# Running sums by scans or by matmuls, and joined pairs of maxima in all units or in the class units alone

### What does this kernel compute?

```python
xn = layernorm(x)                       # x: (4, 2048, 256)
# causal part
q, k = split(xn @ W_attn.T)             # 16 heads of 16 channels
att = softmax(where(tril, q @ k.T * D ** -0.5, -inf))
Id = softmax(eye(T) * 1e4)              # the identity
MC = softmax(tril * 1e4)                # row t: 1 / (t + 1) for the keys up to t
y1 = (beta * att + alpha * Id - gamma * MC) @ xn
# class part: the first 5 tokens are "reg", every other one is in class pos or neg
q, k, v = split(xn @ W_qkv)
sim = mean over heads of (g_info / |g_info|) . (q / |q|)    # per token
pos = (sim - min) / (max - min) > 0.9
# a token attends to the reg keys and to the keys of its own class;
# the reg queries take the mean of both classes
y2 = class_attention(q, k, v, pos) @ W_proj + b_proj
out = x + y1 + y2
```

### What does the change do?

In `prepare` the order of transfers, projections and VectorE's work is another one. The normalisation of `g_info` (`qg`) and the similarity weights come before the statistics of the later tokens. The running sums were scans on VectorE over the turned tokens, transposed back by TensorE; now they are matmuls of the tokens with a triangle of ones (`up_to`), with the sums of the tiles ahead added by a second matmul. The low halves of three weights are made by GpSimd. Of the buffers of values only the column of ones is set. In `attend_plan` the joins begin with unit 8, the first class unit, and not with unit 2.

```diff
@@ -61,7 +61,7 @@
 JOIN_OF_ITEMS = 7
-JOINED_FROM = 2
+JOINED_FROM = 2 * GPB
 JOIN_RING = 2
@@ -88,7 +88,7 @@
 _at = 0
-for _name, _n in (("ident", P), ("tiles_ahead", 2 * (OWN + 32)), ("groups", 32), ("ident_halves", 2 * P), ("mask_max", 2 * P),
+for _name, _n in (("ident", P), ("tiles_ahead", 2 * (OWN + 32)), ("groups", 32), ("up_to", P), ("ident_halves", 2 * P), ("mask_max", 2 * P),
                   ("mask_exp", 2 * P), ("head_ones", 128), ("mean_heads", 2 * H), ("qr_rows", 2),
@@ -262,8 +262,8 @@
     means = [("mean", pp) for pp in range(OWN // 2)]
-    jobs = [("w_mean",)] + [("q", blk, m) for blk in range(4 * EARLY_FOURS) for m in range(KC)]
-    jobs += turns((0, 1)) + [("w_norm", x) for x in range(3)] + turns((2, 3)) + SPLITS[:FIRST] + means
+    jobs = [("w_mean",)] + [("q", blk, m) for blk in range(3) for m in range(KC)] + [("w_norm", x) for x in range(3)]
+    jobs += turns(range(KBLOCKS)) + [("q", 3, m) for m in range(KC)] + SPLITS[:FIRST] + means
     number = {job: n for n, job in enumerate(jobs)}
@@ -304,7 +302,7 @@
         dots, norms = o_ps[:, :], score[:, SRING - 1, :]
-        ahead_sums, begin_sums = slots[:, 0, 0:C], slots[:, 0, C:C + KC * OWN]
+        ahead_sums = slots[:, 0, 0:C]
 
@@ -354,17 +351,15 @@
             own(0)
+            own(1)
             tokens(1)
-            own(1)
-            sp.dma_start(bias[:, :], ins["b_proj"].partition_broadcast(P)).then_inc(bias_in, 16)
             own(2)
+            own(3)
             tokens(2)
-            own(3)
             sp.dma_start(raw_a, ins["w_attn"]).then_inc(weights_in[0], 16)
+            sp.dma_start(raw_f[:, :, C:3 * C], ins["w_qkv"][:, :, C:3 * C]).then_inc(weights_in[1], 16)
+            sp.dma_start(const["shapes"][:, :], ins["shapes"]).then_inc(shapes_in, 16)
             tokens(3)
-            sp.dma_start(const["shapes"][:, :], ins["shapes"]).then_inc(shapes_in, 16)
-            sp.dma_start(raw_f[:, :, C:3 * C], ins["w_qkv"][:, :, C:3 * C]).then_inc(weights_in[1], 16)
-            sp.dma_start(qg[:, :], ins["guide"].partition_broadcast(P)).then_inc(guide_in, 16)
             for name in ("alpha", "beta", "gamma"):
@@ -403,7 +398,7 @@
             pe.wait_ge(centred, 1)
-            for blk in range(4 * EARLY_FOURS):
+            def project(blk):
                 pe.wait_ge(xb_in[blk], 16)
@@ -411,9 +406,9 @@
                     mm.then_inc(made, 1)
-            pe.wait_ge(shapes_in, 16)
-            turn(0)
-            turn(1)
+
+            for blk in range(3):
+                project(blk)
             pe.wait_ge(ones_set, 1)
@@ -423,8 +418,10 @@
                 mm.then_inc(made, 1)
-            turn(2)
-            turn(3)
+            pe.wait_ge(shapes_in, 16)
+            for tb in range(KBLOCKS):
+                turn(tb)
+            project(3)
 
@@ -432,33 +429,31 @@
             mm.then_inc(ahead_made, 1)
+            pe.wait_ge(centred, 2)
+            similarity_dots(nc, dots, similar, 0).then_inc(dots_done, 1)
             pe.wait_ge(squared, 8)
             similarity_norms(nc, norms, const, square, 0).then_inc(norms_done, 1)
+            pe.wait_ge(turned_low, KC * KBLOCKS)
             pe.wait_ge(weights_split, 2)
-            for s, job in enumerate(SPLITS[:FIRST]):
+            for job in SPLITS[:FIRST]:
                 out = begin(job)
-                if job[3] == 0:
-                    pe.wait_ge(free[number["turn", KC - 1, KBLOCKS - 1] % BANKS], number["turn", KC - 1, KBLOCKS - 1] // BANKS + 1)
                 project_tokens(nc, const, xn_t, similar, job, out).then_inc(made, 1)
-                if s == 0:
-                    pe.wait_ge(ahead_copied, 1)
-                    for k in range(KC):
-                        mm = nc.tensor.matmul(begin_sums[:, k * OWN:(k + 1) * OWN], parts_ahead[:, k * P:(k + 1) * P],
-                                              shape_const(const, "groups")[:, 0:OWN], start=True, stop=True)
-                    mm.then_inc(begin_made, 1)
-            pe.wait_ge(centred, 2)
-            similarity_dots(nc, dots, similar, 0).then_inc(dots_done, 1)
+
+            pe.wait_ge(ahead_copied, 1)
             for pp in range(OWN // 2):
                 out = begin(("mean", pp))
-                pe.wait_ge(running_made, 2 * pp + 2)
                 for p in (2 * pp, 2 * pp + 1):
-                    for c in range(KC):
-                        at = p % 2 * C + c * P
-                        mm = nc.tensor.transpose(out[:, at:at + P], running[:, p, c * P:(c + 1) * P], ident)
+                    sums = out[:, p % 2 * C:(p % 2 + 1) * C]
+                    nc.tensor.matmul(sums, shape_const(const, "up_to"), xn[:, 2 * p, :], start=True, stop=False)
+                    mm = nc.tensor.matmul(sums, shape_const(const, "groups")[:, p:p + 1].broadcast_to([P, P]),
+                                          parts_ahead[:, :], start=False, stop=True)
                 mm.then_inc(made, 1)
...
         def _(act):
+            nc.scalar.dma_start(qg[:, :], ins["guide"].partition_broadcast(P)).then_inc(guide_in, 16)
+            nc.scalar.dma_start(bias[:, :], ins["b_proj"].partition_broadcast(P)).then_inc(bias_in, 16)
+
             def square_of(blk, m):
@@ -481,24 +476,26 @@
 
-            for blk in range(3):
+            act.wait_ge(root_asked, 1)
+            nc.scalar.activation(g_inv[:, :], g_n2[:, :], ACT.Sqrt).then_inc(rooted, 1)
+            for blk in range(2):
                 for m in range(KC):
                     square_of(blk, m)
-            square_weights(0)
-            act.wait_ge(root_asked, 1)
+            act.wait_ge(root_asked, 2)
             nc.scalar.activation(rstd[:, :], var[:, :], ACT.Sqrt).then_inc(rooted, 1)
             for m in range(KC):
-                square_of(3, m)
+                square_of(2, m)
+            square_weights(0)
             square_weights(1)
...
             copy_turned(1)
-            act.wait_ge(root_asked, 2)
-            nc.scalar.activation(g_inv[:, :], g_n2[:, :], ACT.Sqrt).then_inc(rooted, 1)
-            copy_turned(2)
-            copy_turned(3)
             act.wait_ge(powers_made, 1)
...
             high_weights(0)
+            copy_turned(2)
+            copy_turned(3)
+            for m in range(KC):
+                square_of(3, m)
             act.wait_ge(norms_done, 1)
@@ -508,14 +505,20 @@
             for x in range(2, 5):
-                high_weights(x)
+                _, raw, of, at = scaled_weights[x]
+                w = raw[:, :, at:at + C]
+                nc.scalar.activation(w, w, ACT.Copy, scale=const["power"][:, of:of + 1]).then_inc(weights_whole, 1)
+            for x in range(2, 5):
+                name, raw, _, at = scaled_weights[x]
+                act.wait_ge(weights_whole, x - 1)
+                nc.scalar.copy(const[name][:, 0, :, at:at + C], raw[:, :, at:at + C]).then_inc(weights_high, 1)
 
...
             nc.gpsimd.memset(const["late"][:, :], 0.0).then_inc(late_set, 1)
-            nc.gpsimd.memset(v_a[:, :, :, :], 1.0).then_inc(values_set, 1)
+            nc.gpsimd.memset(v_a[:, :, :, D:VW], 1.0)
             pool.wait_ge(bias_in, 16)
@@ -538,11 +541,15 @@
             pool.wait_ge(xn_made, KBLOCKS)
-            pool.wait_ge(values_set, 1)
             for t in range(TILES):
                 nc.gpsimd.tensor_copy(v_a[:, t, :, 0:D], xn[:, t, :].rearrange("p (h d) -> p h d", d=D))
+            for x in range(2, 5):
+                name, raw, _, at = scaled_weights[x]
+                pool.wait_ge(weights_high, x + 1)
+                nc.gpsimd.tensor_tensor(const[name][:, 1, :, at:at + C], raw[:, :, at:at + C],
+                                        const[name][:, 0, :, at:at + C], ALU.subtract).then_inc(weights_split, 1)
             pool.wait_ge(weights_split, 5)
-            nc.gpsimd.memset(v_f[:, :, :, :], 1.0)
+            nc.gpsimd.memset(v_f[:, :, :, D:VW], 1.0)
 
@@ -553,6 +560,10 @@
 
+            dve.wait_ge(guide_in, 16)
+            chain.link(nc.vector.tensor_tensor(g_sq[:, :], qg[:, :], qg[:, :], ALU.mult))
+            nc.vector.tensor_reduce(heads_of(g_n2[:, :]), channels_of(g_sq[:, :]), AX.X, ALU.add)\
+              .then_inc(root_asked, 1)
             n = number[("w_mean",)]
@@ -563,16 +574,35 @@
 
-            for t in range(TILES):
-                if t % 4 == 0:
-                    dve.wait_ge(x_in[t // 4], 16)
-                ins_ = nc.vector.bn_stats(stats[:, t, :], xn[:, t, :])
-            chain.link(ins_)
+            def statistics(fours):
+                dve.wait_ge(x_in[fours], 16)
+                for t in range(4 * fours, 4 * fours + 4):
+                    ins_ = nc.vector.bn_stats(stats[:, t, :], xn[:, t, :])
+                return ins_
+
+            dve.wait_ge(rooted, 1)
+            chain.link(nc.vector.reciprocal(g_inv[:, :], g_inv[:, :]))
+            refine_rsqrt(nc.vector, chain, g_inv[:, :], g_n2[:, :], g_t[:, :])
+            chain.link(nc.vector.tensor_tensor(channels_of(qg[:, :]), channels_of(qg[:, :]),
```

(85 more changed lines are left out.)

### What does the profiler show before the change?

The page is one execution under the profiler, slowest core; times in us unless marked ns, Lnnn a source line. Parts: engine busy times, 40 slices in busy tenths (PEclk is TensorE's granted clock), DMA queues, the critical chain, the costliest instruction groups (busy, mean ns, idle before and its releaser), DMA issues.

```text
span 706.6 us, 13133 instructions; the slowest of 8 cores (700.8 to 706.6 us)
## 1 busy us (share of the span) xinstructions
PE 656.0 (93%) x4962; PEld 209.0 (30%) x4962; DVE 562.2 (80%) x1304; ACT 518.1 (73%) x631; POOL 98.3 (14%) x128
## 2 busy tenths in 40 slices
PE   6586599997999999999999999999999999999896
PEld 2252233333532332323322222222322222222223
DVE  2389687767398998999999999899999999999122
ACT  2333124145889889898798898999899889989883
POOL 2630200036603021030000300300003000000000
PEclk9869699999999999999999999999999999999999
DMA  8743822005730300400301200030000000000001
GB/s 168 262 98 89 162 95 118 0 16 126 165 75 1 68 3 1 76 1 2 75 2 32 45 1 2 1 74 1 2 1 2 1 1 1 2 1 1 2 23 38
DMA packets 17702, 32.44 MB, mean 46 GB/s; under 512 B 4712, under 2 KB 12400, under 8 KB 16872
## 3 DMA queue, kind: packets, MB, share of 16 engines
q1 hardware_dynamic: 17160, 30.43, 18.2%
q0 software_dynamic: 480, 1.18, 0.8%
HBM read 22.92 MB, written 7.37 MB: 43 GB/s over the span
## 4 chain that ended last, share of the span: by engine, by line
PE 38%; DVE 9%; ACT 5%; issue 1%; SPq 0%; DMA 0%; ACTq 0%; DVEq 0%
PE o_ps L1666 16%; PE slots L1557 9%; PE score L1632 8%; DVE att_part_max L1877 6%; ACT prob L1782 4%; PE score L1573 1%; DVE sim_tokens L1868 1%; PE slots L1720 1%; PE slots L1734 1%; PE slots L1596 1%; ACT sim_tokens L1767 0%; PE score L1621 0%; DVE att_reg_part L1973 0%; SPq L1469 0%; DMA ops_qt<-att_turned 0%
## 5 line engine op out<-in xcount | busy, mean ns | idle before, releaser
L1782 ACT ACTIVATE prob<-score 128x1024 f32<-128x1024 f32 (+1 forms) x452 | 397.6, 931 | 52.0 <-PE score L1632 37.5
L1877 DVE TENSOR_REDUCE att_part_max<-slots 128x1 f32<-128x512 f32 x522 | 329.2, 684 | 36.5 <-PE slots L1557 32.8
L1557 PE MATMUL slots<-ops_kt,ops_qt 58*128 58x512 f16 (+1 forms) x738 | 193.6, 372 | 5.8 <-DVE att_part_max L1877 2.9
L1632 PE MATMUL score<-ops_qt,ops_kt 60*128 60x512 f16 (+3 forms) x896 | 168.6, 360 | 4.1 <-ACT prob L1782 2.6
L1666 PE MATMUL o_ps<-prob,v_f 128*17 128x512 f32 x1024 | 134.4, 598 | 0.0
L1557 PEld LDWEIGHTS slots<-ops_kt,ops_qt 58*128 58x128 f16 x738 | 52.3, 93 | 145.7 <-DVE att_part_max L1877 94.9
L1632 PEld LDWEIGHTS score<-ops_qt,ops_kt 60*128 60x128 f16 x896 | 43.0, 93 | 133.6 <-ACT prob L1782 105.3
L1666 PE MATMUL o_ps<-prob,v_a 128*17 128x512 f32 (+3 forms) x768 | 80.6, 491 | 0.0
L1874 DVE CUSTOM_DVE_ANT_0 att_unread<-slots,late 128x256 f32<-128x256 f32 (+1 forms) x122 | 63.0, 547 | 14.9 <-PE slots L1557 14.1
L1868 DVE CUSTOM_DVE_ANT_0 sim_tokens<-slots,sim_tokens 128x512 f32<-128x512 f32 x94 | 61.6, 687 | 10.5 <-ACT sim_tokens L1767 7.4
L832 PE MATMUL score<-sim_tokens,w_p 128*128 128x512 f32 x96 | 49.8, 641 | 1.5 <-PEq L268 1.5
(11 more groups left out here) (197 smaller groups left out, 525.0 us busy)
## 6 DMA issues: line engine op xcount, KB each, us to landing
sim_tokens<-in_x_t SPq DMA_DIRECT2D x16, 512.0 KB, 8.0
ops_kt<-k_parts SPq DMA_DIRECT2D x16, 256.0 KB
k_parts<-prob SPq DMA_DIRECT2D x24, 128.0 KB, 2.5
prob<-in_x_own SPq DMA_DIRECT2D x4, 512.0 KB, 13.5
ops_kt<-k_parts SPq DMA_DIRECT2D x16, 128.0 KB
ops_qt<-q_parts SPq DMA_DIRECT2D x16, 128.0 KB
q_parts<-prob SPq DMA_DIRECT2D x12, 128.0 KB, 2.4
k_parts<-ops_kt SPq DMA_DIRECT2D x8, 128.0 KB, 2.4
```

The source lines that it names most:

```text
L1557: nc.tensor.matmul(slots[:, k % SLOTS, 0:w], qt[n % BUFS][rows, a, q0:q0 + P], kt[n % BUFS][rows, a, kb * QB:kb * QB + w], start=True, sto ...
L1632: mm = nc.tensor.matmul(pair[:, par, lo:QB], kt[n % BUFS][rows, a, j * P:(j + 1) * P], qt[n % BUFS][rows, a, i * QB + lo:(i + 1) * QB], st ...
L1782: nc.scalar.activation(prob[:, s % PRING, heads, lo:QB], score[:, banks, lo:QB], ACT.Exp, scale=SCALE).then_inc(exp_done, 1)
L1877: nc.vector.tensor_reduce(most, read, AX.X, ALU.max).then_inc(slot_used, 1)
```

### How long did it take before?

| | |
|---|---|
| time, median of 3 runs | 708.9 us (708.64 to 710.14) |
| the profiled execution: its own time | 708.48 us |
| its span, slowest of 8 cores | 706.6 us (700.8 to 706.6) |
| busy: TensorE, VectorE, ScalarE, GpSimd | 93%, 80%, 73%, 14% |
| 20 to 40 us: TensorE, VectorE busy | 13.12, 11.41 us of 20 |
| 40 to 60 us: TensorE, VectorE busy | 18.00, 16.97 us of 20 |
| 60 to 80 us: TensorE, VectorE busy | 7.15, 17.90 us of 20 |
| 140 to 160 us: TensorE, VectorE, ScalarE busy | 20.00, 13.14, 9.26 us of 20 |
| 160 to 180 us: TensorE, VectorE, ScalarE busy | 16.19, 15.05, 12.40 us of 20 |
| 240 to 280 us: TensorE, VectorE, ScalarE busy | 39.41, 36.67, 36.61 us of 40 |
| 400 to 500 us: TensorE, VectorE, ScalarE busy | 98.67, 92.73, 91.23 us of 100 |
| first joined pair (ReLU of ScalarE) | at 193.7 us |
| granted TensorE clock, 20 to 80 us and from 100 us on | 0.71 to 0.78, 1.00 |

### What was predicted before the run?

VectorE was taken to limit the first part, TensorE to be full in the projections, VectorE and ScalarE both about nine tenths busy afterwards. 709 - 8 (first part) - 12 (joins, net of longer projections) = 689 us, between 677 and 702.

### What happened to the run time?

The kernel now needs 0.54% less time.

The kernel after takes 705.98 us (702.76 to 707.37, 7 runs) beside 709.52 us (708.64 to 710.14, 5 runs) for the one before in the same comparison. The ratio is 0.9946, with a 95% interval of 0.9929 to 0.9964: faster by half a per cent. The forecast was 689 us, 2.8% faster, so the direction held and the size did not. In some executions the cores of one die ran at a lower clock and took some per cent longer: they are left out of every time and ratio here, and where a profile has such cores, one of the others is read.

The account below looks back on a forecast made before the run.

Parts of the forecast that it names:

- Step 1: First part, up to the projections: scans off VectorE, weight halves to GpSimd, token wait filled; 8 us off its end.
- little binds: First part: TensorE's 16 new running-sum matmuls, 0.438 us each, 7 us, would hardly delay anything, as they need no scan.
- Step 2: Projections, where TensorE is full: 40 pairs of matmuls for the moved maxima lengthen them by about 10 us.
- 80 moved maxima: Units 2 and 3: without joins there, 80 maxima, about 46 us of VectorE, can run while TensorE projects.
- Step 3: After the projections: VectorE has about 25 us less; against the projections' 10 us more, 12 us are left.
- ScalarE's relief of 15 us: After the projections: 15 joins of 1.024 us leave ScalarE, 15 us.

### Why the prediction had the direction right and the size wrong

The change made the kernel 0.5% faster (705.98 us, ratio 0.9946, 0.9929 to 0.9964) where 2.8% was forecast. The forecast had three terms.

**The main cause of what was measured: row maxima moved beside the projections, paid for on a full TensorE.** Joins may not be issued before the projections end, so the old joins in the causal units held up the maxima. Without them 57 more maxima, 32.3 us of VectorE, run there. Held back by the plan with nothing else changed, the same kernel took 1.44% more than the one before (ratio 1.0144, 1.0106 to 1.0182): moving them is worth more than the whole gain. In that run the attention behind the first exp took 526.9 us (core 4) where the kernel after has 495.1 us (median core), and the projections 112.0 us where it has 129.7 us. So the move gives back 32 us and costs 18 us. Giving up the 15 joins without the move costs 15 us of attention (527 against 512 us). With only the joins changed in the kernel before, the ratio was 0.9971 (0.9958 to 0.9984), and the stages behind the first part were those of the kernel after.

**Step 1, "8 us off the first part": too much.** In the profiles a median core starts its projections 3.6 us earlier, the slowest 1.8 us (79.2 to 77.4 us), but two single executions of the same first part also differed by 2.3 us. With the first part changed alone the ratio is 0.9993 (0.9972 to 1.0015), none that can be told, and over ten executions a median core gained about 1.4 us. VectorE did lose the scans (6.4 us) and its token wait was filled (12.4 to 1.2 us). The failed step is that of TensorE's new matmuls for the running sums "little binds". In the last 20 us ahead of the projections TensorE went from 7.17 to 17.74 us busy, and VectorE from 18.66 to 11.35 us (core 0), so TensorE is now the full engine there. The running sums cost it 9.7 us where 7 us were estimated and their transposes had cost 3.1 us. The estimate took 0.438 us, the mean of one record, for a matmul, but the 32 records of the like group belong to 16 matmuls.

**Step 2, "the projections grow by about 10 us": too little.** They grew by 13.8 us (115.9 to 129.7). The count was too high: 80 moved maxima, where 57 are, as 4 of unit 2 had been there before and 19 of unit 3 stay behind. The price was too low: 13.7 us of TensorE for 57 are 0.24 us each, where 10 us for 80 are 0.125 us each. That price had all halves in pairs, two at once, at 0.25 us a pair. They do run at once where they stand together, but the next matmul then began 0.32 us later, and of the 57 only 36 ran in pairs and 21 singly. In all, 39 places of 0.32 us are 12.5 us, and the stretch of core 0 grew by 12.4 us.

**Step 3, "VectorE has 25 us less after the projections", worth 22 us: the mechanism was right, the size too large.** VectorE had 433.8 us of work from the first exp to the last copy of `o_ps` and now has 418.0 us, 15.8 us less (core 0), and the attention is 17.1 us shorter. Of VectorE's work 46 us were to move and 32.3 us did, which is more than the missing 9 us. ScalarE's relief of 15 us, which the forecast named beside it, did not shorten the causal stage. With the maxima held back ScalarE had 14.2 us less work there than in the kernel before, VectorE had 12.1 us more, and the stage was 7.0 us longer. In that kernel VectorE is the limit (193.72 us of 202.2). In the kernel after, TensorE is shown busy for 179.8 of 182.4 us and VectorE for 171.28 us, and which of the two ends the stage is not shown.

**What the forecast lacked: the spread of the cores.** In the profiled executions the median core gained 7.7 us, the slowest 1.3 us, and the spread grew from 5.8 to 11.6 us; over all executions it is 9.4 us on average after and 5.5 us before. One cause is a collision. On cores 1, 2 and 4 VectorE's small operation on 128x5 numbers took 4.24 to 4.27 us, 0.17 to 0.32 us on the others, beside GpSimd's 16 copies from SBUF to SBUF. It stood on 12 of 40 cores in the profiles of the five kernels with the new first part, and on none of 16 with the old one. With these copies held until VectorE's scales were made, it took at most 0.21 us on every core, these cores started the projections 4.1 to 6.1 us earlier (the others 0.1 to 2.5 us), the slowest span fell from 705.3 to 699.5 us, and the spread was 5.9 us on average over four executions. The Trainium skill (SBUF — State Buffer, "Who interferes with whom") states that VectorE and GpSimd share one pair of SBUF ports, and that whoever comes first holds it for the whole instruction while the other blocks fully. The traces agree that VectorE is blocked fully, but here the block outlasted one instruction: 4.24 us of wait, across about 12 of 16 copies. The ratio of that run, 0.9933 (0.9908 to 0.9957), points the same way, but its interval overlaps that of the change, so a gain in the metric is not shown.

TensorE's clock is a second difference between the cores. In the kernel before, core 0 had a granted clock of 0.50 (1.2 of 2.4 GHz) at 70 to 80 us, where TensorE was busy for 1.90 us of 10. In the kernel after, cores 0 and 1 kept 1.00 from 70 to 100 us, and their projections took 127.8 and 127.6 us. Cores 2 and 4 fell to 0.61 and 0.50 at 85 to 90 us, behind 5 us in which TensorE was busy for 3.06 and 3.05 us, and theirs took 132.0 and 131.3 us. The other four fell less, to 0.66 to 0.76 in one stretch of 5 us, and took 128.9 to 130.0 us. The Trainium skill (TensorE: Matmul & The Clock Gate, "Part 1: The HAM clock gate") tells of such a gate, half rate when the engine idles and full rate when it is busy; the traces agree in these two levels.

**Still open.** A join costs ScalarE 1.024 us and gives VectorE 1.37 us, so with VectorE as the limit joins from unit 4 on ought to have been faster. They were slower: ratio 1.0135 (1.0098 to 1.0171), with a cast of VectorE blocked for 5.32 us beside GpSimd's negation of the queries (5.38 us). With the negation held until VectorE had packed its maxima, the collision was gone and the stretch from the first exp on still took 510.5 us, not 495.1. TensorE then waited 8.9 us for two negations, but about 5 us of that came from the hold itself. So what the joins cost without the collision is not shown, and about 6 us are not isolated. That the old joins paid something of this kind is not shown either: in the kernel before, one causal negation met an operation of 3.53 us on VectorE, but during the projections, and the two after the first exp met none.

### What carries over to other kernels?

An engine that is full in a stage charges moved work at full price: moving 32 us of VectorE's reads beside TensorE-bound projections cost 14 us, and it paid only because the attention behind them gave back 17 us. Count for both stages, and for the engine that takes over once the present limit is lifted. When the metric is the slowest core, look at each core's start of a stage: a collision of two engines on two or three of eight cores moved their start by some 4 us, and with the new first part alone the slowest core kept next to nothing of what the median core gained. A join that needs a preparation by another engine can hold up TensorE's queue: two negations of 5.4 us made it wait 8.9 us in one run here. And a run that removes a collision by a wait has to be searched for what the wait itself costs, 5 us in that one.

### What did the runs show of the hardware?

A VectorE operation that moves 5 numbers per partition can take 4.24 us, and one with 16 numbers 5.32 us, beside SBUF-to-SBUF work of GpSimd; reads of `slots`, out of PSUM, kept their 0.42 and 0.69 us beside a negation. The block does not end with one of GpSimd's instructions: the 4.24 us cover about 12 of the 16 copies, each 0.35 us on average (5.53 us / 16). Two half-height matmuls of 512 columns (58 rows each) ran at once and took 0.39 us together, as long as one; the full matmul behind them began 0.32 us after them.
